# Order and shape of the weight loads, and routing merged with the experts' first product, in a transformer layer on eight cores

## Chip, cores and metric

One Trainium2 chip, all 8 cores, each of which computes one of the eight sequences of the batch; the cores don't talk to each other. The time of a run is that of the slowest core, in microseconds (us) on the device. Three runs of the kernel before were timed.

## What is computed

One layer: pre-norm causal attention with 16 heads of 128 and a model width of 2048 over 2048 tokens, and after it a feed-forward part in which every token goes to the one of 8 low-rank experts (rank 64) that its routing logits choose.

```python
def _L0_attn_ref(x, W_Q, W_K, W_V, W_O):
    q = jnp.einsum('bsd,hed->bhse', x, W_Q)
    k = jnp.einsum('bsd,hed->bhse', x, W_K)
    v = jnp.einsum('bsd,hed->bhse', x, W_V)
    scores = jnp.einsum('bhse,bhme->bhsm', q, k) * scale
    scores = jnp.where(causal, jnp.float32(-1000000000.0), scores)
    pattern = jax.nn.softmax(scores, axis=-1)
    z = jnp.einsum('bhsm,bhme->bhse', pattern, v)
    return jnp.einsum('bhse,hde->bsd', z, W_O)
def _L0_ffn_ref(x, A, B, Wr, br):
    logits = (x_flat @ Wr.T + br) / TEMPERATURE
    probs = jax.nn.softmax(logits, axis=-1)
    expert_idx = jnp.argmax(probs, axis=-1)
    expert_weight = jnp.max(probs, axis=-1)
    h = jnp.einsum('nd,erd->ner', x_flat, A)
    y = jnp.einsum('ner,eor->neo', h, B) * SCALING
    return sel * expert_weight[:, None]      # sel: y of expert_idx
x = x + _L0_attn_ref(_layernorm(x), ...)
x = x + _L0_ffn_ref(_layernorm(x), ...)
```

## The kernel before, in words

The work of each engine is written out by hand, in program order, with semaphores between the engines. It has three stages.

**Norm.** 16 tiles of 128 tokens of x are loaded by SyncE (`x_load`), their moments taken on VectorE, the scale worked out on GpSimd (`ln_scale`, three small instructions a tile), the norm applied on ScalarE, and TensorE transposes the tile (line 492) into `xnT`, which stays in SBUF as bf16. Between these transposes TensorE already makes V of head pair 0 (`v_unit`, line 371: 16 matmuls of 256 columns for a tile of 128 tokens) and K and Q of head 0 (`qk_unit`, line 382: 16 matmuls of 512 columns).

**Heads.** 256 steps, 16 for each head, one for each tile of queries, in the order `ORDER_A`: 15, 1, 14, 0, 13 and so on, so that long and short rows alternate. Step `seq` on TensorE is `scores(seq)` (lines 402 and 406), then the units that `units_at(h, k)` names, and, where `PVS` has one, the product of the probabilities with V for a pair of tiles (`pv`, lines 419 and 422). In heads 0 to 11 an even step makes a V unit of the next head pair, and an odd one a K or Q unit of the next head; the first V unit of pair 1 stands right behind the scores of step 0 of head 0, the first K unit of head 1 in step 1, and its first Q unit in step 9. VectorE takes the row maximum, ScalarE the exponential, VectorE multiplies by the inverse sum (`normalize`, line 595), and SyncE transposes the probabilities by DMA (`p_turn`, line 973, into `pT`) for `pv`.

**Output and experts.** For each tile of tokens, `out_proj` (line 444) for four blocks of 512 columns, the second norm, a DMA transpose into `gT` (`g_turn`), and then in `experts_in` 16 matmuls of 8 columns for the routing logits (line 457, weights `wrT`, result `r_bank`) and 16 of 512 columns for h of all experts (line 461, `faT`, `h_bank`). VectorE makes of the logits a mask with the expert's weight (`route`, lines 621 to 633, with one exponential on ScalarE, line 757), multiplies h by it (`h_evac`, line 640), TensorE transposes h (`experts_turn`, line 468) and multiplies by B (`experts_out`, line 481). In the loop over 13 tiles `out_proj(i + 2, 3)` stands between `experts_in(i)` and `experts_turn(i)`; the last three tiles have three blocks of `experts_out` of the tile before there.

GpSimd issues the loads of the weights, float32 in memory and bf16 in SBUF, so that the DMA casts. After three whole loads (`load_first`) the weights of K and Q come in 4 pieces for each head and matrix (`load_qk(n, q)`; n = 2 · head + 1 for Q; three buffers in turn, `wqk`), those of V in 8 pieces for a pair (`load_v(pair, q)`, two buffers, `wvp`), those of the output projection in 64 (`load_wo`). A piece of the kernel before is all 128 partitions with 512 float32 of each, so 2 KB read and 1 KB written a line. A buffer's first piece waits until its last user has finished: `load_qk(3, 0)`, Q of head 1, waits for K of head 0, whose buffer it takes. In the head stage every piece is tied to a step (`at_step`). This order is GpSimd's program order, and what stands behind a wait waits as well:

```python
for q in range(4):
    load_qk(3, q)
for q in range(8):
    load_v(1, q)
```

V units of a pair wait for all its 8 pieces (`wv_ld`), K and Q units for all 4 (`wqk_ld`).

Of the kernel before, what the change touches and what calls it, by code (L numbers as in the profile page):

```python
# [6 lines left out]
F32 = mybir.dt.float32  # L7
BF16 = mybir.dt.bfloat16
AF = mybir.ActivationFunctionType
ALU = mybir.AluOpType  # L10
# [3 lines left out]
D = 2048  # L14
NH = 16
NT = 16
DC = 16
NJ = 4
RK = 64
NE = 8  # L20
ER = 512
INVSQ = float(1.0 / np.sqrt(128.0))
MASKED = -1.0e9
# [136 lines left out]
def build_program():  # L160
    nc = bass.Bass("TRN2", target_bir_lowering=False, dynamic_dma_scratch_size=4096)
# [4 lines left out]
    wv_d = nc.dram_tensor("wv", [NH // 2, 128, 2 * D], F32, kind="ExternalInput").ap()  # L166
    wo_d = nc.dram_tensor("wo", [NH * 128, D], F32, kind="ExternalInput").ap()
    fa_d = nc.dram_tensor("fa", [128, DC * ER], F32, kind="ExternalInput").ap()
    fb_d = nc.dram_tensor("fb", [128, 4 * D], F32, kind="ExternalInput").ap()
    wr_d = nc.dram_tensor("wr", [128, DC * NE], F32, kind="ExternalInput").ap()  # L170
    br_d = nc.dram_tensor("br", [128, NE], F32, kind="ExternalInput").ap()
    fab_d = nc.dram_tensor("fab", [128, DC * ER], BF16).ap()
    fbb_d = nc.dram_tensor("fbb", [128, 4 * D], BF16).ap()
# [4 lines left out]
    with es:  # L178
        def sem(name):
            return es.enter_context(nc.semaphore(name))  # L180
# [3 lines left out]
        br_ld = sem("br_ld")  # L184
        wr_ld = sem("wr_ld")
        x_q = [sem(f"x_q{i}") for i in range(4)]
# [9 lines left out]
        wo_ld = sem("wo_ld")  # L196
# [52 lines left out]
        at_xn = region(64 * KB)  # L249
        at_wo = region(64 * KB)  # L250
# [8 lines left out]
        zin = put("zin", [128, 2, NH, 256], BF16, at_xn)  # L259
        faT = put("faT", [128, DC, ER], BF16, at_xn + 16 * KB)  # L260
        fbB = put("fbB", [128, 4, D], BF16, at_xn + 32 * KB)
        woT = put("woT", [128, NH, D], BF16, at_wo)
# [16 lines left out]
        xt = [put(f"xt{i}", [128, D], F32, at) for i, at in enumerate(  # L279
            (at_qkv[0] + 8 * KB, at_qkv[0], at_xn + 48 * KB, at_xn + 56 * KB, at_w + 12 * KB, at_p))]  # L280

# [25 lines left out]
        maskU = const("maskU", [128, 128], BF16, 256)  # L307
        wrT = const("wrT", [128, DC, NE], BF16, 256)
        br_sb = const("br_sb", [128, NE], F32, 32)
# [39 lines left out]
        y_bank = [acc[0][:, 0:512], acc[1][:, 0:512], sc[1][:, 0:512], sc[1][:, 512:1024]]  # L349
        h_bank = sc[2][:, 0:512]  # L350
        r_bank = sc[2][:, 512:512 + NE]

# [3 lines left out]
        def _(pe):  # L356
# [90 lines left out]
            def experts_in(i):  # L447
                pe.wait_ge(g_T[i % 2], 16 * (i // 2 + 1))
                if i == 0:
                    pe.wait_ge(wr_ld, 16)  # L450
                    pe.wait_ge(fa_ld, 128)
                    pe.wait_ge(s_exp, CHUNKS * NH)
                else:
                    pe.wait_ge(ht_ev, i)
                    pe.wait_ge(h_ev, i)
                for dc in range(DC):
                    mm = pe.matmul(r_bank, gT[:, i % 2, dc, :], wrT[:, dc, :],
                                   start=(dc == 0), stop=(dc == DC-1))
                mm.then_inc(r_mm, 1)
                for dc in range(DC):  # L460
                    mm = pe.matmul(h_bank, gT[:, i % 2, dc, :], faT[:, dc, :],  # L461
                                   start=(dc == 0), stop=(dc == DC-1))
                mm.then_inc(h_mm, 1)
# [74 lines left out]
        def _(dve):  # L538
# [96 lines left out]
            def h_evac(t):  # L635
                dve.wait_ge(h_mm, t + 1)
                if t:
                    dve.wait_ge(ht_mm, t)
                dve.wait_ge(dve_own, own[0])
                dve.tensor_tensor(hm[:], h_bank.rearrange("p (e r) -> p e r", e=NE),  # L640
                                  maskw[:].unsqueeze(2).broadcast_to([128, NE, RK]), op=ALU.mult).then_inc(h_ev, 1)

# [156 lines left out]
        def _(pool):  # L799
# [24 lines left out]
            def load_qk(n, q):  # L824
                if n >= 3 and q == 0:
                    pool.wait_ge(qk_mm, qk_last(n - 3))
                src = wq_d if n % 2 else wk_d
                pool.dma_start(out=wqk[:, n % 3, 4*q:4*q+4].rearrange("p c e -> p (c e)"),  # L828
                               in_=src[n // 2, :, 512*q:512*q+512]).then_inc(wqk_ld[n % 3], 16)

# [4 lines left out]
            def load_v(pair, q):  # L835
                if pair >= 2 and q == 0:
                    pool.wait_ge(v_mm, 16 * (pair - 1))
                pool.dma_start(out=wvp[pair % 2][:, 2*q:2*q+2].rearrange("p c e -> p (c e)"),
                               in_=wv_d[pair, :, 512*q:512*q+512]).then_inc(wv_ld[pair % 2], 16)

            def load_wo(i):
                if 56 <= i < 88:
                    c = (i - 56) // 2 * 512
                    dst, src = (fbb_d, fb_d) if i % 2 else (fab_d, fa_d)
                    pool.dma_start(out=dst[:, c:c+512], in_=src[:, c:c+512]).then_inc(f_cast, 16)
# [4 lines left out]
                h, c = piece // 4, piece % 4  # L850
                pool.dma_start(out=woT[:, h, c*512:c*512+512], in_=wo_d[h*128:(h+1)*128, c*512:c*512+512]).then_inc(wo_ld, 16)

# [48 lines left out]
            for t in range(4, NT):  # L901
                ln_scale(t)
                if t == 4:
                    load_first(0)
                    load_first(1)
                if t == 10:
                    load_first(2)
                    pool.dma_start(out=wrT[:].rearrange("p c e -> p (c e)"), in_=wr_d).then_inc(wr_ld, 16)
            for q in range(4):
                load_qk(3, q)  # L910
            for q in range(8):
                load_v(1, q)
            pieces = 0
# [41 lines left out]
        def _(sp):  # L955
# [37 lines left out]
            def load_fa(q):  # L993
                if q == 0:
                    sp.wait_ge(f_cast, 16 * 32)
                    sp.wait_ge(qk_mm, qk_count(15, 3))
                sp.dma_start(out=faT[:, 2*q:2*q+2, :].rearrange("p c e -> p (c e)"),
                             in_=fab_d[:, 1024*q:1024*q+1024]).then_inc(fa_ld, 16)

# [100 lines left out]
```

## Time and profile before

| | us |
|---|---|
| median of 3 runs | 1369.19 |
| lowest, highest | 1366.75, 1370.59 |
| profiled execution, its own time | 1364.33 |
| its span on the slowest core (core 7) | 1362.8 |
| spans of the eight cores | 1352.9 to 1362.8 |

The profiled execution's own time is 1.5 us more than its span on the slowest core, and 4.9 us below the median of the timed runs. A stage's rows are read on core 7. In a timeline, matmuls of one kind are drawn together, and the end of the group lies some 0.17 us beyond the start of the next one, since they are pipelined: what a group costs is the distance from its start to the next group's. "x16" is the number of instructions, and the bracket at the end of a row tells how long the engine stood idle before it and what ended that.

### The profile page before, as it was taken

How to read it: one execution, taken by the hardware profiler on the slowest of the kernel's cores; microseconds unless marked ns; L12 is line 12 of the kernel's file. 1: busy time of each engine (PE TensorE's matmuls, PEld its weight loads, DVE VectorE, ACT ScalarE, POOL GpSimd, SP SyncE). 2: the span in 40 equal slices, each digit the busy share in tenths (PEclk: the TensorE clock that was granted, in tenths of full speed). 3: DMA queues.
4: the chain of work that ended last, by engine and by line, in shares of the span. 5: the costliest groups of instructions: out<-in, count | busy, mean ns of one | idle time of the engine just before them, and what ended most of it. 6: DMA issues, size and time to landing. Idle time of an engine off the chain costs nothing.

```text
span 1362.8 us, 26133 instructions; the slowest of 8 cores (1352.9 to 1362.8 us)
## 1 busy us (share of the span) xinstructions
PE 1296.0 (95%) x8256; PEld 760.9 (56%) x8256; DVE 759.6 (56%) x1600; ACT 575.1 (42%) x1218; POOL 252.2 (19%) x523
## 2 busy tenths in 40 slices
PE   2896999999999999999999999998799999999998
PEld 2663666666666666666666654665444444444443
DVE  5742555555556555555555557555665444444445
ACT  2542555555555555555555556555442101101010
POOL 2212112121221212112111101100002213323122
PEclk9997999999999999999999999999999999999999
DMA  8915899898999998899898968955877978876853
GB/s 249 291 34 75 123 147 125 131 143 123 140 125 143 137 134 131 137 133 131 135 136 126 142 102 140 141 102 115 169 151 157 143 152 161 135 172 116 152 124 139
DMA packets 396148, 189.47 MB, mean 139 GB/s; under 512 B 329680, under 2 KB 379600, under 8 KB 393968
## 3 DMA queue, kind: packets, MB, share of 16 engines
q1 hardware_dynamic: 345920, 114.74, 49.1%
q0 software_dynamic: 50096, 73.07, 33.2%
q8 instruction: 71, 1.16, 0.4%
q14 instruction: 61, 0.50, 0.1%
HBM read 121.18 MB, written 28.84 MB: 110 GB/s over the span
## 4 chain that ended last, share of the span: by engine, by line
PE 84%; DMA 7%; DVE 3%; issue 2%; ACT 2%; POOL 1%; SPq 0%; DVEq 0%; ACTq 0%; POOLq 0%
PE acc L382 30%; PE acc L371 15%; PE sc L444 13%; PE sc L402 8%; PE acc L419 8%; PE sc L461 4%; PE acc L481 2%; PE sc L481 2%; DMA pT<-pbig 2%; DMA gT<-gb 2%; DMA xst<-x 2%; DVE negm L576 1%; ACT pbig L744 1%; PE sc L406 1%; DMA wqk<-wk 1%
## 5 line engine op out<-in xcount | busy, mean ns | idle before, releaser
L382 PE MATMUL acc<-xnT,wqk 128*128 128x512 bf16 x2048 | 467.2, 382 | 2.9 <-DMA wqk<-wk 2.9
L576 DVE TENSOR_REDUCE negm<-sc 128x1 f32<-128x1024 f32 (+7 forms) x256 | 241.7, 985 | 177.7 <-PE sc L402 155.1
L382 PEld LDWEIGHTS acc<-xnT,wqk 128*128 128x128 bf16 x2048 | 196.6, 99 | 224.6 <-issue 9.7
L371 PE MATMUL acc<-wvp,xnT 128*128 128x256 bf16 x2048 | 249.2, 276 | 11.1 <-DMA wvp<-wv 11.0
L744 ACT ACTIVATE pbig<-sc,nmx 128x1024 bf16<-128x1024 f32 (+7 forms) x256 | 234.8, 924 | 35.8 <-DVE nmx L579 35.6
L371 PEld LDWEIGHTS acc<-wvp,xnT 128*128 128x128 bf16 x2048 | 196.5, 99 | 42.3 <-issue 15.2
L444 PE MATMUL sc<-woT,zin 128*128 128x512 bf16 x900 | 204.0, 379 | 0.0
L402 PE MATMUL sc<-kT,qT 128*128 128x512 bf16 (+3 forms) x640 | 161.5, 350 | 12.9 <-ACT pbig L744 10.9
L715 ACT ACTIVATE vs<-acc 128x256 bf16<-128x256 f32 x128 | 49.1, 384 | 238.8 <-PE acc L371 238.5
L444 PEld LDWEIGHTS sc<-woT,zin 128*128 128x128 bf16 x900 | 87.8, 98 | 105.4 <-issue 0.3
L419 PE MATMUL acc<-pT,vs 128*128 128x256 bf16 x1024 | 133.5, 274 | 6.7 <-DMA pT<-pbig 3.8
L570 DVE TENSOR_REDUCE nmx<-sc 128x1 f32<-128x256 f32 (+7 forms) x128 | 96.6, 754 | 75.5 <-PE sc L406 75.4
L419 PEld LDWEIGHTS acc<-pT,vs 128*128 128x128 bf16 x1024 | 99.7, 98 | 31.8 <-issue 8.1
L602 DVE TENSOR_TENSOR xt<-sc,xt 128x512 f32<-128x512 f32 x60 | 41.4, 690 | 130.1 <-PE sc L444 122.2
L744 ACT ACTIVATE psmall<-sc,nmx 128x256 bf16<-128x256 f32 (+7 forms) x128 | 95.0, 743 | 23.0 <-DVE nmx L570 22.1
L402 PEld LDWEIGHTS sc<-kT,qT 128*128 128x128 bf16 x640 | 57.9, 98 | 57.7 <-issue 20.3
L752 ACT ACTIVATE gb<-xt,nmr,rstd 128x2048 bf16<-128x2048 f32 x16 | 33.5, 2093 | 133.6 <-POOL nmr L821 133.6
L595 DVE TENSOR_SCALAR pbig<-pbig,rinv 128x1920 bf16<-128x1920 bf16 (+7 forms) x128 | 81.7, 638 | 14.1 <-DVE rinv L590 0.6
L828 POOL DMA_DIRECT2D wqk<-wq x60 | 31.8, 530 | 218.7 <-ACT pbig L744 148.2
L725 ACT ACTIVATE kT<-acc 128x512 bf16<-128x512 f32 x64 | 38.2, 597 | 76.4 <-PE acc L382 76.4
L723 ACT ACTIVATE qT<-acc 128x512 bf16<-128x512 f32 x64 | 38.2, 597 | 73.8 <-PE acc L382 73.8
L588 DVE TENSOR_TENSOR ssum<-sums 128x1 f32<-128x1 f32 x128 | 20.0, 156 | 87.3 <-ACT pbig L744 86.9
(81 smaller groups left out, 1098.9 us busy)
## 6 DMA issues: line engine op xcount, KB each, us to landing
xst<-x SPq DMA_DIRECT2D x15, 1024.0 KB, 17.1
out<-xt POOLq DMA_DIRECT2D x60, 256.0 KB, 4.0
xt<-x POOLq DMA_DIRECT2D x52, 256.0 KB, 11.8
woT<-wo POOLq DMA_DIRECT2D x64, 128.0 KB, 5.2
wqk<-wq POOLq DMA_DIRECT2D x60, 128.0 KB, 4.0
zd<-zs SPq DMA_DIRECT2D x120, 64.0 KB, 2.5
wvp<-wv POOLq DMA_DIRECT2D x56, 128.0 KB, 3.5
wqk<-wk POOLq DMA_DIRECT2D x56, 128.0 KB, 4.0
```

What stands on the lines that cost most here:

```text
L371: mm = pe.matmul(acc[b][:, 0:256], xnT[:, j, dc, c:c+128], wvp[pair % 2][:, dc, :], start=(dc == 0), stop=(dc == DC-1))
L382: mm = pe.matmul(acc[b][:, 0:512], wqk[:, n % 3, dc, :], xnT[:, j, dc, :], start=(dc == 0), stop=(dc == DC-1))
L402: mm = pe.matmul(sc[n % 3][:, o:o+k1-k0], qT[h % 2][:, tile*128:(tile+1)*128], kT[h % 2][:, k0:k1], start=True, stop=(k1 < keys))
L419: pe.matmul(acc[b][:, 0:256], vs[(h // 2) % 2][:, blk, e0:e0+128], blocks[:, blk, :], start=(blk == 0), stop=False)
L444: mm = pe.matmul(o_bank(i, dmc), z, woT[:, h, dmc*512:(dmc+1)*512], start=(h == 0), stop=(h == NH-1))
L461: mm = pe.matmul(h_bank, gT[:, i % 2, dc, :], faT[:, dc, :], start=(dc == 0), stop=(dc == DC-1))
L481: mm = pe.matmul(y_bank[dmc], hmT[:, i % 2, q, :], fbB[:, q, dmc*512:(dmc+1)*512], start=(q == 0), stop=(q == 3))
L570: dve.tensor_reduce(nmx[:, r:r+1], sc[n % 3][:, 0:keys], axis=AX.X, op=ALU.max, negate=True).then_inc(s_max, 1)
L576: then_own(dve.tensor_reduce(negm[:, r, c:c+1], sc[n % 3][:, 0:min(1024, keys - 1024 * c)], axis=AX.X, op=ALU.max, negate=True))
L595: dve.tensor_scalar(rows, rows, rinv[:, q:q+1], None, op0=ALU.mult).then_inc(s_nrm, 1)
L715: act.activation(vs[pair % 2][:, tile, :], acc[bank_of[("v", pair, tile)]][:, 0:256], AF.Copy).then_inc(v_ev, 1)
L744: act.activation(p_rows(seq)[:, 1024*c:1024*c+w], sc[n % 3][:, 0:w], AF.Exp, bias=nmx[:, seq % 4:seq % 4 + 1], accum_out=sums[:, seq % 4, ...
```

## The change

1. GpSimd issues the 8 pieces of V of pair 1 ahead of the 4 pieces of Q of head 1.
2. The routing weights move into the experts' first matrix: `faT` is 520 columns wide, 256 of experts 0 to 3, 8 of the routing, 256 of experts 4 to 7. `experts_in` has 16 matmuls of 264 columns, which raise `r_mm`, and 16 of 256, which raise `h_mm`. The two halves lie in two banks of PSUM, and `h_evac` reads both. `wrT`, its load and its semaphore go.
3. The pieces of the weights of the heads are cut by partitions: 32 partitions with 2048 float32 of each, 8 KB read and 4 KB written a line. Their number, order and waits stay, as do their bytes.

Some tiles in SBUF move by 256 bytes with this.

```diff
-        faT = put("faT", [128, DC, ER], BF16, at_xn + 16 * KB)
+        faT = put("faT", [128, DC, EW], BF16, at_xn + 16 * KB)
...
-        h_bank = sc[2][:, 0:512]
-        r_bank = sc[2][:, 512:512 + NE]
+        h_low = sc[2][:, 0:HA]
+        h_high = sc[2][:, 512:768]
+        h_both = sc[2][:].rearrange("p (a x) -> p a x", a=2)[:, :, 0:256]
+        r_bank = sc[2][:, 256:HA]
...
                 for dc in range(DC):
-                    mm = pe.matmul(r_bank, gT[:, i % 2, dc, :], wrT[:, dc, :],
+                    mm = pe.matmul(h_low, gT[:, i % 2, dc, :], faT[:, dc, 0:HA],
                                    start=(dc == 0), stop=(dc == DC-1))
                 mm.then_inc(r_mm, 1)
                 for dc in range(DC):
-                    mm = pe.matmul(h_bank, gT[:, i % 2, dc, :], faT[:, dc, :],
+                    mm = pe.matmul(h_high, gT[:, i % 2, dc, :], faT[:, dc, HA:EW],
                                    start=(dc == 0), stop=(dc == DC-1))
                 mm.then_inc(h_mm, 1)
...
-                dve.tensor_tensor(hm[:], h_bank.rearrange("p (e r) -> p e r", e=NE),
-                                  maskw[:].unsqueeze(2).broadcast_to([128, NE, RK]), op=ALU.mult).then_inc(h_ev, 1)
+                dve.tensor_tensor(hm[:].rearrange("p (a e) r -> p a e r", a=2),
+                                  h_both.rearrange("p a (e r) -> p a e r", e=NE // 2),
+                                  maskw[:].rearrange("p (a e) -> p a e", a=2).unsqueeze(3).broadcast_to(
+                                      [128, 2, NE // 2, RK]), op=ALU.mult).then_inc(h_ev, 1)
...
-                pool.dma_start(out=wqk[:, n % 3, 4*q:4*q+4].rearrange("p c e -> p (c e)"),
-                               in_=src[n // 2, :, 512*q:512*q+512]).then_inc(wqk_ld[n % 3], 16)
+                pool.dma_start(out=wqk[32*q:32*q+32, n % 3].rearrange("p c e -> p (c e)"),
+                               in_=src[n // 2, 32*q:32*q+32, :]).then_inc(wqk_ld[n % 3], 16)
...
-                pool.dma_start(out=wvp[pair % 2][:, 2*q:2*q+2].rearrange("p c e -> p (c e)"),
-                               in_=wv_d[pair, :, 512*q:512*q+512]).then_inc(wv_ld[pair % 2], 16)
+                r, c = 32 * (q // 2), q % 2
+                pool.dma_start(out=wvp[pair % 2][r:r+32, 8*c:8*c+8].rearrange("p c e -> p (c e)"),
+                               in_=wv_d[pair, r:r+32, 2048*c:2048*c+2048]).then_inc(wv_ld[pair % 2], 16)
...
-                pool.dma_start(out=woT[:, h, c*512:c*512+512], in_=wo_d[h*128:(h+1)*128, c*512:c*512+512]).then_inc(wo_ld, 16)
+                pool.dma_start(out=woT[r:r+32, h, :], in_=wo_d[h*128+r:h*128+r+32, :]).then_inc(wo_ld, 16)
...
                     load_first(2)
-                    pool.dma_start(out=wrT[:].rearrange("p c e -> p (c e)"), in_=wr_d).then_inc(wr_ld, 16)
+            for q in range(8):
+                load_v(1, q)
             for q in range(4):
                 load_qk(3, q)
-            for q in range(8):
-                load_v(1, q)
```

GpSimd's order at the end of the norm stage. `vare`, `rstd` and `nmr` are the scale of the last tile, `wvp_52` is V's buffer for pair 1, `wqk<-wq` Q of head 1; the row after those is K of head 2. Before:

```order
L805 TENSOR_TENSOR vare<-mv,epsv 128x1
L807 TENSOR_TENSOR rstd<-vare,mhalf 128x1
L809 TENSOR_SCALAR nmr<-mv,rstd 128x1
L828 DMA wqk<-wq 128x512 x4
L838 DMA wvp_52<-wv 128x512 x8
L828 DMA wqk<-wk 128x512 x4
```

And changed:

```order
L807 TENSOR_TENSOR vare<-mv,epsv 128x1
L809 TENSOR_TENSOR rstd<-vare,mhalf 128x1
L811 TENSOR_SCALAR nmr<-mv,rstd 128x1
L841 DMA wvp_52<-wv 32x2048 x8
L830 DMA wqk<-wq 32x2048 x4
L830 DMA wqk<-wk 32x2048 x4
```

V's eight pieces stand right behind the last tile's scale, ahead of the four of Q with their wait, and each piece has 32 partitions.

TensorE's order around `experts_in` in the loop of the last stage, of one tile. `woT` rows are `out_proj`, `gT` is the normed tile. Before:

```order
L444 MATMUL sc<-woT,z_55 128x512
L457 MATMUL sc<-wrT,gT 128x8 x16
L461 MATMUL sc<-faT,gT 128x512 x16
L444 MATMUL sc<-woT,zin 128x512 x15
L444 MATMUL sc<-woT,z_55 128x512
L468 MATMUL sc<-idb,hm 128x128 x4
```

And changed:

```order
L445 MATMUL sc<-woT,z_55 128x512
L457 MATMUL sc<-faT,gT 128x264 x16
L461 MATMUL sc<-faT,gT 128x256 x16
L445 MATMUL sc<-woT,zin 128x512 x15
L445 MATMUL sc<-woT,z_55 128x512
L468 MATMUL sc<-idb,hm 128x128 x4
```

The number of matmuls stays; the eight routing columns have moved into the first sixteen, and the 512 columns of h are in two halves.

## Rows read from the trace of the kernel before

**Rows 1.** Head of the page, and busy time of each engine
```profile
span 1362.8 us, 26133 instructions; the slowest of 8 cores (1352.9 to 1362.8 us)
...
PE 1296.0 (95%) x8256; PEld 760.9 (56%) x8256; DVE 759.6 (56%) x1600; ACT 575.1 (42%) x1218; POOL 252.2 (19%) x523
```

**Rows 2.** Waits: engine, line, what ended them, us in total, times, longest
```profile
PE acc L371 <- DMA wvp<-wv: 11.0, 1, 11.0
```

**Rows 3.** Timeline of TensorE, steps 0 to 3 of head 0: start, us, instructions
```profile
109.99 0.22 PE L406 MATMUL sc<-maskU,idb 128*128 128x128 bf16 x1
121.19 3.57 PE L371 MATMUL acc<-wvp,xnT 128*128 128x256 bf16 x16 [10.99 <-DMA wvp<-wv]
...
124.88 4.22 PE L382 MATMUL acc<-xnT,wqk 128*128 128x512 bf16 x16
128.94 0.97 PE L402 MATMUL sc<-kT,qT 128*128 128x512 bf16 x4
...
129.80 1.91 PE L371 MATMUL acc<-wvp,xnT 128*128 128x256 bf16 x16
131.55 0.22 PE L402 MATMUL sc<-kT,qT 128*128 128x128 bf16 x1
...
135.12 0.92 PE L402 MATMUL sc<-kT,qT 128*128 128x512 bf16 x4
```

**Rows 4.** Timeline of GpSimd, end of the norm stage
```profile
85.56 0.26 POOL L809 TENSOR_SCALAR nmr<-mv,rstd 128x1 f32<-128x1 f32 x1 [0.17 <-POOL rstd L807]
105.13 2.21 POOL L828 DMA_DIRECT2D wqk<-wq  x4 [19.30 <-PE acc L382]
107.31 4.25 POOL L838 DMA_DIRECT2D wvp<-wv  x8
```

**Rows 5.** Windows: stretch, us; then after the engines PEclk, DMA share, GB/s
```profile
20.00:30.00 10.00, 6.84 (x48) 5.52 (x48) 5.92 (x11) 2.12 (x2) 1.74 (x5) 1.00 0.99 288
...
60.00:95.00 35.00, 33.84 (x314) 24.89 (x312) 23.02 (x35) 19.33 (x19) 7.18 (x20) 1.00 0.34 93
...
110.00:121.00 11.00, 0.21 (x2) 0.00 (x0) 2.34 (x3) 0.00 (x0) 1.56 (x3) 0.61 0.91 108
121.00:129.00 8.00, 7.81 (x35) 4.37 (x36) 1.50 (x4) 3.03 (x7) 1.06 (x2) 0.68 0.07 12
```

**Rows 6.** Timeline of TensorE, experts of one tile in the last stage
```profile
1113.52 0.55 PE L457 MATMUL sc<-wrT,gT 128*128 128x8 bf16 x16
1113.92 3.61 PE L461 MATMUL sc<-faT,gT 128*128 128x512 bf16 x16
1117.37 3.40 PE L444 MATMUL sc<-woT,zin 128*128 128x512 bf16 x15
```

**Rows 7.** Timeline of VectorE, the same tile: first of routing, its last, and `h_evac`
```profile
1115.19 0.15 DVE L621 TENSOR_TENSOR lg<-sc,br_sb 128x8 f32<-128x8 f32 x1
...
1116.70 0.29 DVE L633 TENSOR_SCALAR maskw<-msk,mtop,wsc 128x8 f32<-128x8 f32 x1
1117.78 0.69 DVE L640 TENSOR_TENSOR hm<-sc,maskw 128x512 bf16<-128x512 f32 x1 [0.79 <-PE sc L461]
```

**Rows 8.** Timeline of TensorE, two places with a wait around the experts
```profile
1070.83 0.54 PE L457 MATMUL sc<-wrT,gT 128*128 128x8 bf16 x16 [1.58 <-DMA gT<-gb]
...
1338.30 0.38 PE L468 MATMUL sc<-idb,hm 128*128 128x128 bf16 x4 [1.26 <-DVE hm L640]
```

**Rows 9.** DMA queues and landing times, heads 8 to 12 (600 to 823 us)
```profile
q1 hardware_dynamic: 73920, 19.34, 55.5%
q0 software_dynamic: 10083, 9.18, 34.6%
...
pT<-pbig SPq DMA_TRANSPOSE x31, 5.7
```

**Rows 10.** Timeline, head 4: transpose of tile 14 of the queries, product that reads it
```profile
421.61 2.36 SPq L973 DMA_TRANSPOSE pT<-pbig  x1
...
431.34 1.80 PE L419 MATMUL acc<-pT,vs 128*128 128x256 bf16 x15
```

**Rows 11.** Waits of TensorE in heads 11 to 13 (800 to 900 us)
```profile
PE acc L419 <- DMA pT<-pbig: 1.7, 3, 0.7
```

More of the change, by code:

```diff
@@ L21 @@
 ER = 512
+EW = ER + NE
+HA = ER // 2 + NE
 INVSQ = float(1.0 / np.sqrt(128.0))
@@ L167, in build_program @@
     wo_d = nc.dram_tensor("wo", [NH * 128, D], F32, kind="ExternalInput").ap()
-    fa_d = nc.dram_tensor("fa", [128, DC * ER], F32, kind="ExternalInput").ap()
+    fa_d = nc.dram_tensor("fa", [128, DC * EW], F32, kind="ExternalInput").ap()
     fb_d = nc.dram_tensor("fb", [128, 4 * D], F32, kind="ExternalInput").ap()
-    wr_d = nc.dram_tensor("wr", [128, DC * NE], F32, kind="ExternalInput").ap()
     br_d = nc.dram_tensor("br", [128, NE], F32, kind="ExternalInput").ap()
-    fab_d = nc.dram_tensor("fab", [128, DC * ER], BF16).ap()
+    fab_d = nc.dram_tensor("fab", [128, DC * EW], BF16).ap()
     fbb_d = nc.dram_tensor("fbb", [128, 4 * D], BF16).ap()
@@ L184, in build_program @@
         br_ld = sem("br_ld")
-        wr_ld = sem("wr_ld")
         x_q = [sem(f"x_q{i}") for i in range(4)]
@@ L247, in region @@
             return at
-        at_xn = region(64 * KB)
+        at_xn = region(64 * KB + 256)
         at_wo = region(64 * KB)
@@ L259, in build_program @@
         zin = put("zin", [128, 2, NH, 256], BF16, at_xn)
-        faT = put("faT", [128, DC, ER], BF16, at_xn + 16 * KB)
-        fbB = put("fbB", [128, 4, D], BF16, at_xn + 32 * KB)
+        faT = put("faT", [128, DC, EW], BF16, at_xn + 16 * KB)
+        fbB = put("fbB", [128, 4, D], BF16, at_xn + 32 * KB + 256)
         woT = put("woT", [128, NH, D], BF16, at_wo)
@@ L279, in build_program @@
         xt = [put(f"xt{i}", [128, D], F32, at) for i, at in enumerate(
-            (at_qkv[0] + 8 * KB, at_qkv[0], at_xn + 48 * KB, at_xn + 56 * KB, at_w + 12 * KB, at_p))]
+            (at_qkv[0] + 8 * KB, at_qkv[0], at_xn + 48 * KB + 256, at_xn + 56 * KB + 256, at_w + 12 * KB, at_p))]
         def p_rows(seq):
@@ L307, in build_program @@
         maskU = const("maskU", [128, 128], BF16, 256)
-        wrT = const("wrT", [128, DC, NE], BF16, 256)
         br_sb = const("br_sb", [128, NE], F32, 32)
@@ L449, in experts_in @@
                 if i == 0:
-                    pe.wait_ge(wr_ld, 16)
                     pe.wait_ge(fa_ld, 128)
@@ L837, in load_v @@
                     pool.wait_ge(v_mm, 16 * (pair - 1))
-                pool.dma_start(out=wvp[pair % 2][:, 2*q:2*q+2].rearrange("p c e -> p (c e)"),
-                               in_=wv_d[pair, :, 512*q:512*q+512]).then_inc(wv_ld[pair % 2], 16)
+                r, c = 32 * (q // 2), q % 2
+                pool.dma_start(out=wvp[pair % 2][r:r+32, 8*c:8*c+8].rearrange("p c e -> p (c e)"),
+                               in_=wv_d[pair, r:r+32, 2048*c:2048*c+2048]).then_inc(wv_ld[pair % 2], 16)
             def load_wo(i):
                 if 56 <= i < 88:
-                    c = (i - 56) // 2 * 512
-                    dst, src = (fbb_d, fb_d) if i % 2 else (fab_d, fa_d)
-                    pool.dma_start(out=dst[:, c:c+512], in_=src[:, c:c+512]).then_inc(f_cast, 16)
+                    w, dst, src = (512, fbb_d, fb_d) if i % 2 else (EW, fab_d, fa_d)
+                    c = (i - 56) // 2 * w
+                    pool.dma_start(out=dst[:, c:c+w], in_=src[:, c:c+w]).then_inc(f_cast, 16)
                     return
@@ L849, in load_wo @@
                 piece = i if i < 56 else i - 32
-                h, c = piece // 4, piece % 4
-                pool.dma_start(out=woT[:, h, c*512:c*512+512], in_=wo_d[h*128:(h+1)*128, c*512:c*512+512]).then_inc(wo_ld, 16)
+                h, r = piece // 4, 32 * (piece % 4)
+                pool.dma_start(out=woT[r:r+32, h, :], in_=wo_d[h*128+r:h*128+r+32, :]).then_inc(wo_ld, 16)
             def load_z(j, q):
@@ L997, in load_fa @@
                 sp.dma_start(out=faT[:, 2*q:2*q+2, :].rearrange("p c e -> p (c e)"),
-                             in_=fab_d[:, 1024*q:1024*q+1024]).then_inc(fa_ld, 16)
+                             in_=fab_d[:, 2*EW*q:2*EW*q+2*EW]).then_inc(fa_ld, 16)
             def load_fb(q):
@@ L1086 @@
     br = np.asarray(L0_ffn_br, dtype=np.float32).reshape(1, NE)
+    fa = fa.transpose(2, 1, 0)
+    wr = wr.transpose(2, 1, 0)
+    half = ER // 2
     shared = {
@@ L1091 @@
         "wo": np.ascontiguousarray(wo.transpose(0, 2, 1).reshape(NH * 128, D)),
-        "fa": np.ascontiguousarray(fa.transpose(2, 1, 0).reshape(128, DC * ER)),
+        "fa": np.ascontiguousarray(np.concatenate([fa[:, :, :half], wr, fa[:, :, half:]], axis=2).reshape(128, DC * EW)),
         "fb": np.ascontiguousarray(fb.transpose(1, 3, 0, 2).reshape(128, 4 * D)),
-        "wr": np.ascontiguousarray(wr.transpose(2, 1, 0).reshape(128, DC * NE)),
         "br": np.ascontiguousarray(np.broadcast_to(br, (128, NE))),
```

## Prediction

> **What bounds the kernel now.** I read the head of the page first. TensorE is busy for 1296.0 of 1362.8 us, 95% of the span on the slowest core, and no other engine passes 56% [rows 1]. So a change gives time in two ways only: it ends one of TensorE's idle stretches, or it shortens TensorE's own work where that runs without a gap. The waits of TensorE come next. One of them happens once and is long: the first V unit of pair 1 waits 11.0 us for its weights [rows 2]. The timeline of TensorE shows where: the scores of step 0 of head 0 end at about 110.2, and V begins at 121.19 [rows 3]. The timeline of GpSimd shows why. It is done with the norm's last scale at 85.8, then stands for 19.3 us until TensorE has made K of head 0, issues Q's four pieces at 105.13 and only then V's eight from 107.31 on [rows 4]. V's pieces need nothing that happens in those 19.3 us; they stand behind Q's wait. The windows add the clock: in the idle stretch and the 8 us behind it the granted clock is 0.61 and 0.68 of full speed, elsewhere 1.00 [rows 5]. Last, the last stage: there TensorE runs nearly without a gap, so each of its matmuls counts.
>
> **Part 1, V ahead of Q.** The eight pieces are issued from 85.8 and are needed at 110.2, 24.4 us later. Before, twelve pieces of this size took 16.1 us from first issue to the end of the wait (105.13 to 121.19) [rows 3, 4]; eight are two thirds of that, 10.7 us. They land near 97, and would be in time at twice that. The DMA engines have room there: their share is 0.34 from 60 to 95 us, against 0.91 while the twelve pieces ran [rows 5]. So the idle 10.99 us go. With them goes what the low clock cost: from V at 121.19 to the scores at 128.94 it is 7.75 us for a V unit, a short score and a K unit, and at full clock, from 129.80 to 135.12, 5.32 us [rows 3]. Of the difference of 2.43, 0.06 is the shorter score of the second stretch; 2.37 are the clock's, which falls from its upper to its lower level while TensorE stands idle and is back by 129. Together 13.4 us, and all of it lies on TensorE, so the end moves by as much.
>
> Q's four pieces keep their wait and their issue time of 105.1, as they are now first behind it. They are used in step 9 of head 0. Steps 2 and 3 together run from 128.94 to 135.12 [rows 3], 3.1 us a step, so step 9 comes some 28 us behind the scores of step 0, and the cover is over 25 us for a landing in some 6. In the new place V's pieces have no wait of their own, and delay no scale, as they stand behind the last one.
>
> **Part 2, routing in the experts' matrix.** Now a tile costs 1113.52 to 1113.92, 0.40 us, for the sixteen matmuls of 8 columns, and 1113.92 to 1117.37, 3.45 us, for sixteen of 512: 3.85 us [rows 6]. For sixteen of 256 columns, each with its own weights, the V unit from 129.80 to 131.55 gives 1.75 us [rows 3]. Two halves are 3.50, and 8 more columns on 256 add 3% of one, 0.055: 3.555 us. That is 0.295 us less for a tile. The number of weight loads stays at 32.
>
> The logits now come later, at the end of the first half: 1113.52 + 1.80 + 0.17 = 1115.5, while VectorE came to them at 1115.19. Its routing takes 1.80 us from `lg` to the end of `maskw` [rows 7], so it ends at 1117.3, just when h is ready (1113.52 + 3.555 + 0.17 = 1117.25); `h_evac`, 0.69 us, ends at 1118.1, and the transposes need it only after another block of `out_proj`, at 1120.5. The new wait is hidden by 2.4 us. In the last three tiles the cover is twelve matmuls of 512, 2.6 us, and still 1.4 us are left. `h_evac` reads the same 512 values from two banks; I cost that at nothing, under the same cover.
>
> Two tiles give nothing. The second waits 1.58 us for its transposed input, and TensorE will only be there 0.3 earlier because of the first; and the first of the last three waits 1.26 us for `hm` behind ScalarE, which the halves don't move [rows 8]. Fourteen tiles by 0.295 are 4.1 us. The bounds: if the split cost nothing and the 8 columns neither, 0.40 us a tile, 5.6 us; if each of the sixteen matmuls more of h cost, beyond its columns, the 25 ns that a routing matmul costs now (0.40 us by 16), 0. I take 4.1, as the V units are of just this shape.
>
> **Part 3, pieces by partitions.** Weights travel on GpSimd's queue (q0), the transposes of the probabilities on SyncE's (q1). In heads 8 to 12 they take 34.6% and 55.5% of the sixteen engines, so 90% together, and a transpose of the longer rows lands 5.7 us after its issue [rows 9]. TensorE doesn't wait for them: in head 4 the transpose of tile 14 is issued at 421.61, lands near 427.3, and its product starts at 431.34 [rows 10]; 4 us of cover. Only in heads 11 to 13 the cover is used up: 3 waits, 1.7 us [rows 11]. Weights land long before use. So shorter weight traffic gives between 0 and 1.7 us, and longer traffic costs nothing up to those 4 us. No row shows the new shape, 8 KB read for 4 KB written on 32 partitions, beside transposes. I take 0, since 623 us of full DMA load pass without one wait, and keep -1.7 and the case of slower transposes for the range. Issuing costs GpSimd about 0.53 us a piece (4.25 for 8 [rows 4]), off the path in any case.
>
> The windows say of the twelve pieces that they moved 108 GB/s at a DMA share of 0.91 [rows 5]: the engines were nearly full at that rate. The Trainium skill (SBUF — State Buffer, Door 1: The DMA port swizzle) speaks against the change: 32 neighbouring partitions reach 8 of the 16 ports, where 128 reach all, and it gives 189 against 328 GB/s for 1 MiB. By it a piece could be written half as fast; its 189 lies above the 108 seen here, so the sum would stay, but its rule is the fourth rival.
>
> **Sum.** 13.4 + 4.1 + 0 = 17.5 us. The profiled execution took 1364.33 us, 1.5 more than its span, and would take 1346.8. The median of the runs is 4.9 us above it, and gives 1369.2 - 17.5 = **1351.7 us**.
>
> **Rivals.**
> *The forecast*, 0.68: about 1348 to 1355 with the scatter of the runs (1366.75 to 1370.59).
> *The second part fails*, 0.12: the half-width matmuls or the later logits eat the 4.1, or a little more. For it: the logits meet a margin of only 0.05 us at VectorE. Against: the V units' price. At zero gain 1355.8, at as much loss 1359.9.
> *The lines relieve the DMA*, 0.15: fewer, longer lines take less of the engines, transposes land sooner, the 1.7 us in heads 11 to 13 go, and 1 to 2 us of later low clock with them: 1348.
> *Slower transposes*, 0.05, the one on the other side. Place: the DMA engines in heads 0 to 13, some 770 us. If a byte of weights takes 1.5 times the engine time, q0 needs 51.9%, with q1 107.4%: the stage becomes DMA-bound, TensorE waits at `pv`, and 770 us grow by 7.4%, 57 us: 1409. Engines are full from a factor of 1.29 on, and the kernel is slower than before from 1.35, where 2.3% of 770 us eat the 17.5. For it: 90% are taken already. Against: the loads of x, lines of 8 KB of float32, move 288 GB/s at a share of 0.99 [rows 5], while the pieces with their 2 KB read twice the 108 GB/s that they write, 216, at 0.91. Longer lines cost the engines less a byte there, not more, though on 128 partitions. By the skill's ports alone the factor could reach 2, which is 190 us more.
>
> That part 1 doesn't do what it says would need V's pieces to take over 24.4 us, 2.3 times the 10.7; this comes only with the last rival.
>
> **How the numbers follow.** 1351.7 is the likeliest case's. The range goes from 1346, the relief with a run at the lower edge of the scatter, to 1359, most of the failed second part; outside lie the slower transposes and the edges. 0.3%, or 4.1 us, is about what a measurement can tell from no change; 1365.1 and below is faster. All cases but the fourth are there, with 0.03 left for a failure of more than one part: faster 0.92, same 0.03, slower 0.05.
>
> **What would show it.** In the profile after, TensorE's wait for `wvp` is gone, V of pair 1 starts within 0.3 us of the mask's matmul near 110, at clock 1.00, and GpSimd's eight `wvp` rows start at 85.8. A tile's two expert groups take 1.80 and 1.75 us, and no wait for `hm` appears but the one near 1320. The transposes' landing time stays within 1 us of 5.7. Wrong would be: a wait for `wqk` in step 9 of head 0, waits of line 419 for `pT` in heads 1 to 10, or an expert tile of 3.85 us or more.

## The result and the profile after

The changed kernel is faster: ratio 0.991 to the kernel before, 95% interval 0.9883 to 0.9937, so 12.3 us of 1370.5 (8.6 to 16.0). The medians of all executions are 1359.6 us and, of the kernel before beside it, 1370.51. In some executions the cores of a die run at a lower clock; they are left out of every ratio here, which is why a ratio is given and not a difference of medians. In a second series the ratio was 0.9898 (0.9865 to 0.9932), 14 us. The forecast was 17.5 us, ratio 0.987. Of the 1369.2 us that it started from, the ratio 0.991 makes 1356.9, where 1351.7 was forecast with a range of 1346 to 1359.

The profiled execution took 1353.89 us; its slowest core is now core 1, with the page's head:

```profile
span 1352.3 us, 26131 instructions; the slowest of 8 cores (1341.2 to 1352.3 us)
...
PE 1288.1 (95%) x8256; PEld 777.7 (58%) x8256; DVE 760.4 (56%) x1600; ACT 575.0 (43%) x1218; POOL 244.1 (18%) x522
```

**Part 1.** The timelines of GpSimd and, below, of TensorE on core 1 at the start of the heads, which answer to [rows 3, 4]:

```profile
84.84 3.99 POOL L841 DMA_DIRECT2D wvp<-wv  x8 [0.17 <-issue]
103.95 1.94 POOL L830 DMA_DIRECT2D wqk<-wq  x4 [15.13 <-PE acc L383]
```

```profile
108.82 0.22 PE L407 MATMUL sc<-maskU,idb 128*128 128x128 bf16 x1
108.88 1.91 PE L372 MATMUL acc<-wvp,xnT 128*128 128x256 bf16 x16
...
110.79 3.62 PE L383 MATMUL acc<-xnT,wqk 128*128 128x512 bf16 x16
114.24 0.97 PE L403 MATMUL sc<-kT,qT 128*128 128x512 bf16 x4
```

V follows the mask's matmul by 0.06 us, without a wait. V, a short score and K take 108.88 to 114.24, 5.36 us, where it was 7.75. The granted clock of the 12 us around them is 1.00. Both halves of the term are there, 11 us of idle time and 2.4 of clock.

**Part 2.** The timeline of TensorE for one tile of the experts, which answers to [rows 6]:

```profile
1106.99 1.96 PE L457 MATMUL sc<-faT,gT 128*128 128x264 bf16 x16
1108.80 1.91 PE L461 MATMUL sc<-faT,gT 128*128 128x256 bf16 x16
1110.54 3.40 PE L445 MATMUL sc<-woT,zin 128*128 128x512 bf16 x15
```

1.81 and 1.74, together 3.55 us, as worked out. The one wait for `hm` that was expected to stay, and to grow by 0.3, is 1.57 us, at 1328.69.

**Part 3, and what is missing.** The waits of TensorE on core 1 (engine, line, what ended them, us, times, longest):

```profile
PE sc L403 <- ACT pbig L746: 11.8, 14, 2.3
PE acc L420 <- DMA pT<-pbig: 10.5, 5, 4.7
PE acc L420 <- DMA pT<-psmall: 2.0, 1, 2.0
```

Waits for transposes of the probabilities are 12.5 us here, where core 1 of the kernel before had 4.4; in the mean over the cores they grew from 4.7 to 9.4. The longest stands in step 2 of head 13, in the timeline of TensorE. It is shown with the next product behind it:

```profile
862.15 2.08 PE L420 MATMUL acc<-pT,vs 128*128 128x256 bf16 x9 [4.69 <-DMA pT<-pbig]
...
869.39 0.93 PE L420 MATMUL acc<-pT,vs 128*128 128x256 bf16 x7
```

The idle time is not all that it costs. The granted clock from 862.15 to 866 is 0.50, and from this product to the next it is 7.24 us, where core 4, which does not wait there, takes 4.60 (853.92 to 858.52): 2.6 us more.

The number of matmuls names the product: a pair of query tiles p has 2p + 1 of them, so x9 is p = 4, tiles 9 and 8. These tiles are made in steps 12 and 14 of a head, and the product runs in step 2 of the next. Steps 12 to 15 are also the ones in which GpSimd issues eight pieces of woT, two a step. The timeline of GpSimd and SyncE shows them together:

```profile
842.47 1.46 POOL L854 DMA_DIRECT2D woT<-wo  x3 [0.78 <-ACT psmall L746]
...
845.45 3.42 SPq L975 DMA_TRANSPOSE pT<-psmall  x1
846.23 1.08 POOL L854 DMA_DIRECT2D woT<-wo  x2 [2.29 <-ACT pbig L746]
847.57 0.97 POOL L854 DMA_DIRECT2D woT<-wo  x2 [0.26 <-issue]
...
849.02 3.92 SPq L975 DMA_TRANSPOSE pT<-pbig  x1
853.10 5.91 SPq L975 DMA_TRANSPOSE pT<-psmall  x1
```

The transpose at 849.02 is tile 8's. The chain of waits has it 12.88 us in flight, and the product waits for it; the issue of the next one, of tile 6, takes 5.91 us. In the kernel before the same issue in head 12 takes 1.2 to 3.0 us on the eight cores. The view of DMA queues shows no relief either: q0's share is 32.9% on core 1, where it was 32.8%, though its packets went from 50096 to 27296.

```profile
q0 software_dynamic: 27296, 73.07, 32.9%
```

### The profile page after: what moved, and what is told of

It is laid out like the page before. It is cut to its first block, busy times and chain, and to the rows that moved or that the text cites. A ratio compares the mean times of both kernels' runs of the same rounds, so it can differ in the third digit from the quotient of the medians.

```text
span 1352.3 us, 26131 instructions; the slowest of 8 cores (1341.2 to 1352.3 us)
## 1 busy us (share of the span) xinstructions
PE 1288.1 (95%) x8256; PEld 777.7 (58%) x8256; DVE 760.4 (56%) x1600; ACT 575.0 (43%) x1218; POOL 244.1 (18%) x522
## 3 DMA queue, kind: packets, MB, share of 16 engines
q0 software_dynamic: 27296, 73.07, 32.9%
## 4 chain that ended last, share of the span: by engine, by line
PE 84%; DMA 8%; DVE 3%; issue 2%; ACT 2%; SPq 1%; POOL 0%; DVEq 0%; ACTq 0%; POOLq 0%
PE acc L383 31%; PE acc L372 14%; PE sc L445 14%; PE acc L420 8%; PE sc L403 8%; DMA pT<-pbig 3%; PE acc L481 2%; PE sc L481 2%; PE sc L457 2%; PE sc L461 2%; DMA gT<-gb 2%; DMA xst<-x 2%; DVE negm L576 1%; ACT pbig L746 1%; PE sc L407 1%
## 5 line engine op out<-in xcount | busy, mean ns | idle before, releaser
L372 PE MATMUL acc<-wvp,xnT 128*128 128x256 bf16 x2048 | 245.7, 273 | 0.1
L420 PE MATMUL acc<-pT,vs 128*128 128x256 bf16 x1024 | 134.0, 274 | 13.0 <-DMA pT<-pbig 10.5
L420 PEld LDWEIGHTS acc<-pT,vs 128*128 128x128 bf16 x1024 | 99.8, 98 | 38.8 <-issue 14.7
```

What stands on the lines that cost most here:

```text
L372: mm = pe.matmul(acc[b][:, 0:256], xnT[:, j, dc, c:c+128], wvp[pair % 2][:, dc, :], start=(dc == 0), stop=(dc == DC-1))
L420: pe.matmul(acc[b][:, 0:256], vs[(h // 2) % 2][:, blk, e0:e0+128], blocks[:, blk, :], start=(blk == 0), stop=False)
```

## The experiments

Two measures are used. The ratio to the kernel before, timed beside each, has an interval of some 0.2 to 0.4% to either side, so neighbours among the variants are not told apart by it. The second is the sum over the eight cores of TensorE's waits for transposes up to 900 us in the profiled execution, split into the product x9 and all the others (mostly x15, x13 and x11 of head 12). The last column is the range over the cores of the longest time that one transpose took from issue to landing. These columns come from one execution of each kernel, and the changed kernel, which has two, shows what one is worth: its waits of x9 near 860 us are 37.8 us in the first and 14.9 in the second, those of all the heads 42.3 and 34.5. So a difference such as 16 against 21 is not told apart, one such as 6 against 34 is.

| kernel | ratio (95%) | x9, us (longest) | others, us (longest) | longest landing, us |
|---|---|---|---|---|
| before | 1 | 1.7 (0.9) | 9.9 (1.3) | 9.0 to 11.0 |
| part 1 alone | 0.9905 (0.988 to 0.9931) | 3.8 (2.2) | 21.8 (3.0) | 9.1 to 11.6 |
| part 2 alone | 0.9948 (0.9928 to 0.9969) | 1.5 (1.0) | 9.7 (1.2) | 9.5 to 13.5 |
| part 3 alone | 1.0009 (0.9987 to 1.0032) | 25.7 (8.2) | 3.6 (1.0) | 9.2 to 17.7 |
| parts 1 and 2 | 0.9877 (0.9856 to 0.9898) | 6.0 (1.9) | 19.3 (3.1) | 9.6 to 11.7 |
| changed | 0.991 (0.9883 to 0.9937) | 42.3 (7.0) | 6.7 (1.4) | 10.6 to 15.8 |
| changed, again | 0.9898 (0.9865 to 0.9932) | 34.5 (9.4) | 5.4 (0.9) | 10.3 to 17.1 |
| changed, woT old | 0.9885 (0.9868 to 0.9901) | 17.7 (4.6) | 5.4 (0.7) | 9.9 to 14.2 |
| changed, K, Q, V old | 0.9895 (0.9878 to 0.9912) | 15.5 (7.1) | 20.0 (3.4) | 10.0 to 16.1 |
| changed, last eight spread | 0.9875 (0.9857 to 0.9892) | 16.2 (4.6) | 9.4 (1.6) | 9.5 to 14.7 |
| parts 1 and 2, last eight spread | 0.99 (0.9884 to 0.9916) | 2.3 (1.2) | 37.6 (6.7) | 9.3 to 13.3 |
| woT old, last eight spread | 0.987 (0.9839 to 0.99) | 4.6 (1.5) | 15.4 (2.2) | 8.9 to 13.3 |
| changed, spread in every head | 0.9904 (0.9882 to 0.9926) | 0 | 43.2 (5.0) | 9.7 to 11.7 |
| changed, every fourth partition | 0.9894 (0.9854 to 0.9934) | 21.1 (7.7) | 7.7 (1.1) | 9.8 to 17.2 |

### Each part alone

Part 1 alone is the kernel before with the two loops exchanged:

```diff
             for q in range(8):
                 load_v(1, q)
+            for q in range(4):
+                load_qk(3, q)
```

(The loop of four stood ahead.)

> The kernel before with part 1 alone: V of pair 1 issued ahead of Q of head 1, weights in the old pieces, routing apart. In the changed kernel TensorE waits 4.7 us (core 1) for a transpose of the probabilities near 862 us, where the kernel before waits 0.6. Theory A (the long lines of the weight pieces hold the transposes up in the burst of eight woT pieces at the end of head 12): with the old lines this wait stays under 1.5 us on every core, the wait for wvp is gone, and the time falls by 13.4 us, 0.2 either way of a ratio of 0.990. Theory B (the earlier start of the heads shifts transposes against that burst, and the shape has no part in it): the wait of 4 to 7 us appears here too, and the time falls by 8 to 10 us only, ratio 0.993 to 0.994.

Ratio 0.9905, 13.0 us: the full term, as theory A wants, and the wait for `wvp` is gone on every core. But the wait at x9 is 2.2 us on core 1, above the 1.5 of theory A, and those near 820 us (x15) grew to 3.0 at the longest. Both are below the 4 of theory B. So the earlier start makes the waits around head 12 longer, though not by the 4 to 7 us looked for.

Part 2 alone has the diff of `experts_in`, `h_evac` and `faT` as printed above, with the old loads.

> The kernel before with part 2 alone, the routing in the experts' matrix. Both theories: an expert tile costs 3.55 us in place of 3.85, fourteen tiles give 4.1 us, ratio 0.997; the waits for transposes near 860 us stay as before, under 1 us each, and the wait of 11 us for wvp stays. If the loads of fa with 520 columns, which share the cast's queue, disturb the heads, the time would be unchanged or longer.

The ratio is 0.9948, 7.1 us (4.2 to 9.9), above the 4.1 forecast. A tile takes 1115.01 to 1116.81 for its first half and some 1.74 for the second, so TensorE saves what was worked out; the waits for transposes are those of before. In the profiled executions the last stage, from the first matmul of line 457 to the end of the span, takes 311.6 us in the mean over the cores before and 306.1 with part 2 alone, 5.5 us less, and with part 1 there already it shrinks from 311.3 to 306.8, 4.5 less. That is near the 4.1; the stage of the heads takes the same time. Where the rest of the 7.1 comes from isn't shown.

Part 3 alone has the three changed `dma_start` of the pieces.

> The kernel before with part 3 alone, the pieces by partitions with 8 KB lines. Theory A: waits of line 419 for transposes of 4 to 7 us near 870 us appear on most cores, and the time grows by 3 to 6 us, ratio 1.002 to 1.004. Theory B: waits there stay near the 1.7 us of before, and the time is within 1 us of before, ratio 1.000. If longer lines relieved the engines, the wait for wvp would shrink from 11 us by 1 to 2 and the time with it.

The time is unchanged within 0.3%, and yet not because nothing happens: at x9 the waits are 25.7 us in place of 1.7, and one of them is 8.23 us (timeline of TensorE, core 1):

```profile
879.25 2.08 PE L419 MATMUL acc<-pT,vs 128*128 128x256 bf16 x9 [8.23 <-DMA pT<-pbig]
```

At the other products they fell from 9.9 to 3.6. And the wait for `wvp`, which stays without part 1, shrank from 10.3 us in the mean over the cores (8.5 to 12.1) to 8.0 (6.9 to 9.1), as the last sentence of the expectation had it. So effects of opposite sign lie under the unchanged time, for each core 3.0 us more at x9 and 0.8 and 2.3 us less at the other two. The 2.3 us can't be had in the changed kernel, where part 1 has ended that wait.

The changed kernel without part 3 has the old `dma_start` of the pieces:

> The changed kernel without part 3: parts 1 and 2 with the old pieces of 128 partitions and 2 KB lines. Theory A: the full 17.5 us of the forecast, ratio 0.987, faster than the changed kernel by 4 to 6 us, and no wait for a transpose above 1.5 us before 900 us. Theory B: as the changed kernel, ratio 0.991, with a wait of 4 to 7 us near 860 us.

0.9877, or 16.8 us, near the forecast's 17.5. No landing takes over 11.7 us, where the changed kernel has 15.8. Six waits are above the 1.5 us of theory A, 3.06 the longest, so that its limit failed, and none reaches the 4 of theory B.

### Which of the pieces

The changed kernel with woT alone in its old pieces:

```diff
-                h, r = piece // 4, 32 * (piece % 4)
-                pool.dma_start(out=woT[r:r+32, h, :], in_=wo_d[h*128+r:h*128+r+32, :]).then_inc(wo_ld, 16)
+                h, c = piece // 4, piece % 4
+                pool.dma_start(out=woT[:, h, c*512:c*512+512], in_=wo_d[h*128:(h+1)*128, c*512:c*512+512]).then_inc(wo_ld, 16)
```

> The changed kernel with woT's pieces alone in their old shape (128 partitions, 2 KB lines); K, Q and V keep the 8 KB lines. Theory A (woT's eight pieces in a burst at the end of head 12, with long lines, hold up the transposes): waits for transposes between 800 and 900 us fall from a mean of 5.6 us over the cores (7.0 us the longest single one) to about 3 us with none above 3.1, as without part 3, and the ratio is near 0.988. Theory C (the long lines hold up transposes wherever they run, woT or not): the waits stay over 4 us in the mean, ratio 0.990 to 0.991.

The other way round, `load_qk` and `load_v` of before in the changed kernel:

> The changed kernel with K's, Q's and V's pieces in their old shape; woT keeps the 8 KB lines. Theory A: the waits between 800 and 900 us stay at a mean of 5 to 6 us with single ones of 5 to 7, ratio near 0.991. Theory C: they fall by half, as most of the traffic has short lines again, ratio 0.989.

Where K, Q and V have short lines (parts 1 and 2; K, Q, V old), the other products wait for some 20 us over the cores; where they have long ones, for 5 to 7. So the long lines of K, Q and V do relieve the transposes, by 13 to 14 us over eight cores, 1.7 a core. At x9 the long lines cost: with both kinds long the waits are 34 to 42 us, with either kind alone 16 to 18, with neither 6. Theory A named woT alone, but here each kind has a part.

The limits of the two theories, over 800 to 900 us, decide less. With woT old the mean is 2.8 us a core, as theory A wants and against the over 4 of theory C, but three waits (4.6, 4.3 and 4.1) lie above the 3.1 that A set. With K, Q and V old it is 3.6 us, below the 5 to 6 of theory A; C's half of 5.6 would be 2.8. The changed kernel itself has 5.6 there in one execution and 2.5 in the other, so that this mean of one execution can't separate them.

### The burst

The last eight pieces are issued one a step, in the changed kernel and in parts 1 and 2 with the old pieces:

```diff
                         if h < 12:
                             load_v(h // 2 + 2, 4 * (h % 2) + k - 4)
+                        elif h == 12:
+                            load_wo(pieces)
+                            pieces += 1
...
-                    elif pieces < 88 or (h >= 12 and pieces < 96):
+                    elif h == 12:
+                        load_wo(pieces)
+                        pieces += 1
+                    elif pieces < 88:
```

(The last branch goes on with two pieces as before.)

> The changed kernel, all three parts, with the last eight woT pieces of head 12 spread: one in each of the steps 4 to 7 and 12 to 15 in place of two in each of 12 to 15. Theory A: with no burst, no wait for a transpose above 1.5 us between 800 and 900 us, mean under 1.5 us, and the time is 4 to 5 us below the changed kernel's, ratio 0.987 to 0.988. Theory C, or a theory in which the start of the heads decides: the waits stay above 3 us, ratio 0.990 to 0.991.

> Parts 1 and 2 with the old pieces, and the last eight woT pieces spread as in the run before. Theory A: what is left of waits between 800 and 900 us in the kernel without part 3 (3.0 us in the mean, 3.1 the longest) goes too; 1350.6 us less 1 to 2, ratio 0.986. Theory C: the same. If those waits come from the transposes alone and not from the burst, they stay and the ratio is 0.988.

In both, no core waits at x9 near 860 us any more: the burst is a cause of that wait. The 16.2 us at x9 that the table has for the changed kernel with its last eight spread all lie before 600 us, in heads whose bursts stayed. Its mean of 1.2 us between 800 and 900 us is what theory A wants, and the longest wait there, 1.64 at x13, is just above its limit. The median, 1349.14 us, is the lowest of that series of four kernels, by less than their intervals. With short lines the pieces that moved to steps 4 to 7 came with a wait at x15 of 4.5 to 6.7 us on five cores, where the longest had been 3.06, and the time was no better than without the spread, against theory A. On core 1 (timeline of TensorE; the granted clock from 824 to 828 is 0.54):

```profile
824.80 3.17 PE L420 MATMUL acc<-pT,vs 128*128 128x256 bf16 x15 [6.71 <-DMA pT<-pbig]
```

Then the combination: woT in short lines and its last eight spread, K, Q and V in long ones.

> Parts 1 and 2, the 8 KB lines for K, Q and V, woT in the old pieces of 2 KB lines, and the last eight woT pieces spread over steps 4 to 7 and 12 to 15 of head 12. Theory D (two separate places: the product of the ninth-longest rows, x9, whose transposes fly beside woT's eight pieces of steps 12 to 15, waits when these pieces come in a burst or in long lines; the product x15 of head 12, whose transposes fly beside K's pieces and whatever stands in steps 4 to 7, waits when those lines are short): neither wait passes 1 us on any core, no wait before 800 us above 0.6, and the ratio is 0.986 to 0.987, the best of all. Theory E (which core waits and where is chance of the moment, the waits have no fixed cause): single waits of 3 us and more on some cores again, ratio 0.988 to 0.990.

The ratio is 0.987, the lowest of all, but its interval takes in seven others. x15 waits 0.9 us at most, as theory D wants. x9 no longer waits near 860; its 4.6 us are four waits of 0.6 to 1.5 before 800, three of them above the 0.6 that D allows. And x13 waits up to 2.2 us, which D did not name. Theory E's single waits of 3 us and more did not come.

All of woT's pieces and the casts spread, one in steps 3, 7, 11 to 14 and two in 15:

```diff
-                    elif pieces < 88 or (h >= 12 and pieces < 96):
-                        load_wo(pieces)
-                        load_wo(pieces + 1)
-                        pieces += 2
+                    for _ in range((k >= 12) + (k % 4 == 3)):
+                        if pieces < 88 or (h >= 12 and pieces < 96):
+                            load_wo(pieces)
+                            pieces += 1
```

(It stands behind the chain of `elif`, whose last branch it replaces, so that it also acts in steps 3, 7 and 11.)

> The changed kernel, all three parts, with woT's pieces and the casts of fa and fb spread in every head: one in each of the steps 3, 7, 11, 12, 13 and 14 and two in step 15, in place of two in each of 12 to 15. Theory D: the scattered waits at x9 before 800 us (1.1 and 3.2 on core 1 of the changed kernel, 1.2 to 4.6 in the spread one) go to under 1 us, as does the one near 860; ratio 0.986 to 0.987. Theory E: they stay, and the ratio is 0.988 or more.

x9 waits nowhere, on no core, and the longest landing is 11.7 us with the same long lines that made 15 to 17. But x15 and x11 now wait, 43.2 us over the cores, up to 5.02 on core 5:

```profile
845.66 2.51 PE L420 MATMUL acc<-pT,vs 128*128 128x256 bf16 x11 [5.02 <-DMA pT<-pbig]
```

The time, 0.9904, is that of the changed kernel. Theory D was right on x9 and wrong on the time, as it did not have the waits at x11 and x15. That x11 reads the transpose of tile 10, which SyncE issues at 835.56 and which takes 9.8 us to land; the piece that moved to step 11 is issued at 835.99. So the spreads took the wait from one product and brought one at another, whose transposes fly beside the moved pieces.

### Lines or partitions

```diff
-                pool.dma_start(out=woT[r:r+32, h, :], in_=wo_d[h*128+r:h*128+r+32, :]).then_inc(wo_ld, 16)
+                pool.dma_start(out=woT[r:128:4, h, :], in_=wo_d[h*128+r:h*128+128:4, :]).then_inc(wo_ld, 16)
```

with r = piece % 4, and the same for K, Q and V.

> The changed kernel with the same pieces count, bytes and 8 KB lines, but each piece takes every fourth partition (q, q + 4, and so on) in place of 32 neighbours. Line length theory (two long lines in each DMA engine hold the transposes' lines up): nothing changes, waits of 5 to 7 us at x9 near 860 us on most cores, ratio 0.991. Theory of the partitions (by the Trainium skill, SBUF — State Buffer, Door 1, 32 neighbours share 8 ports, while every fourth partition reaches all 16): the waits fall to those of the kernel without part 3, 3 us in the mean of 800 to 900 us, ratio 0.988, and woT pieces of 6.2 us median land sooner.

woT's pieces land in a median of 5.1 to 5.6 us on the eight cores, with 32 neighbours in 5.5 to 6.5 and 5.4 to 6.7 (the two executions of the changed kernel), and with the old pieces of all partitions in 4.7 to 5.4 in the kernel before, but in 5.0 to 6.9 with part 1 alone. The Trainium skill (SBUF — State Buffer, Door 1: The DMA port swizzle) has 32 neighbours on 8 of the 16 ports and all 128 partitions on 16; the direction agrees with it, the scatter of the old pieces leaves it weakly shown. The waits at x9 are 21.1 us, below both executions of the changed kernel, and the mean between 800 and 900 us is the 3.0 of the second theory; the changed kernel's own second execution has 2.5 there. One wait is 7.72 us (core 5), one landing took 17.2.

So which partitions a piece takes has a part at most; the long waits don't need neighbours. The ratio, 0.9894 (0.9854 to 0.9934), tells nothing apart.

> The changed kernel itself again, unchanged, beside the others on this chip. All theories: ratio 0.991, within 0.002, and waits of 4 us and more at x9 near 860 us on at least three cores. Theory E alone would let them be elsewhere or absent.

The ratio is 0.9898, and again ten waits are at x9, this time eight of them before 800 us, and only two near 860, of 9.36 and 5.5. Three cores were looked for there, and two have it. On which core and in which head the wait falls changes from one execution to the next, so theory E is right on that; that the long ones fall at x9 doesn't change.

## Why the prediction came out as it did

The time lies in the stated range, but not for the reason that the range was given for: its upper part stood for a failure of part 2, which came as forecast or better, and what fell short was part 3, for which the range had only the DMA-bound case beyond it. That the shortfall fitted into the margin is luck.

**Part 1, 13.4 us: right.** The idle time, the clock and the new start are there as worked out, and part 1 alone gave 13.0 us.

**Part 2, 4.1 us: right in its mechanism**, 3.55 us a tile; alone it measured 7.1, and 4.1 is just outside its interval (4.2 to 9.9). Parts 1 and 2 alone add up to 20.1 and together give 16.8. The last stage itself became 4.5 and 5.5 us shorter, so the mechanism accounts for about the 4.1.

**Part 3, 0 us: this is the step that failed.** The sentence was "longer traffic costs nothing up to those 4 us", and the 4 us were read at the product of tiles 15 and 14 [rows 10]. (Those rows are of head 5, not of head 4.) The rows of another product were as near and say something else. In the kernel before (core 7, timeline of SyncE, then of TensorE), tile 8 of head 4 is transposed beside woT's pieces and used in step 2 of head 5:

```profile
406.63 3.32 SPq L973 DMA_TRANSPOSE pT<-pbig  x1
```

```profile
417.12 1.15 PE L419 MATMUL acc<-pT,vs 128*128 128x256 bf16 x9
```

The DMA view of that microsecond gives its time to landing:

```profile
pT<-pbig SPq DMA_TRANSPOSE x1, 8.8
```

It lands at 415.4, and the cover, the time between landing and use, is 1.7 us. For tile 8 of head 12 it was gone: that transpose had the longest landing of the core, 10.5 us, and a wait of 0.6 stood behind it. Head 12 is the one without V units, and has the same transposes in less time: from its x9 to the next one are 50.4 us (816.6 to 867.0), where it was 57.4 (359.7 to 417.1). With both kinds of long lines the longest landing is 13.6 to 17.1 us on six cores in one execution and on five in the other, and the cover fails by up to 7 and 9 us. Against parts 1 and 2 alone the waits before 900 us grew from 25.3 to 49.0 and 39.9 us over eight cores, 1.8 to 3.0 us a core, and the one of 4.7 us shown above cost another 2.6 us by the clock. By the ratios (0.9877 against 0.991 and 0.9898) part 3 takes 3 to 4.5 us on top of parts 1 and 2, but the intervals overlap and the kernels were timed in different series: the waits are shown, their price in time is not clear of the scatter.

**The rivals.** "The lines relieve the DMA" was half right: K's, Q's and V's do, by 1.7 us a core, at x15 and x11, and in part 3 alone the twelve pieces behind the wait for `wvp` came 2.3 us sooner; but q0's share did not fall, which was its reason. "Slower transposes" named the right place, `pv` in the heads, and the wrong size and reason: its point was engines that are full, but q0's share stayed at 32.9%. What grew is not the sum of the traffic but the time of single transposes in a burst. The forecast had set as a sign against itself "waits of line 419 for pT in heads 1 to 10"; they came, 1.08 us at 174 and 3.19 at 522 on core 1 (line 420 in the changed kernel). The other sign, a landing time within 1 us of 5.7, held at 5.4: it is a median, and does not see the few long ones.

**Why a long line beside a transpose is dear** is only argued. The trace shows SyncE's issue of tile 6's transpose at 5.91 us in the burst, where it was 1.2 to 3.0, so its queue is held up. By the queue views of core 1, 32.8% of 16 engines over 1359.7 us and 50096 packets make a mean of 0.14 us a packet of q0 before, and 32.9% and 27296 packets 0.26 us after, while one of q1 takes 0.03. The Trainium skill (DMA: Bandwidth & Descriptors, Queues, rings and completion order) says that an engine changes between queues only at the end of a packet. By that rule the transposes would stand longer behind each packet of q0, but no run isolates this. Nor is the length of the lines alone enough: without the burst the same lines gave no landing above 11.7 us. Open as well: why the earlier start alone (part 1) raises the other waits in head 12 from 9.9 to 21.8 us.

**Versions that beat the kernel before by more**: parts 1 and 2 with the old pieces (0.9877), the changed kernel with the last eight pieces spread (0.9875), and the same with woT in old lines (0.987) are each below the changed kernel's 0.991 and 0.9898. Their intervals overlap with it, so that they beat the changed kernel too is likely and not shown; among them no difference is shown.

## What to carry to other kernels

Issue what has no wait ahead of what has one, on every in-order queue: that gave 13 us here for two exchanged loops, and with the idle stretch went the 2.4 us of low clock behind it. Before the shape of a transfer is changed, find for every consumer of the other queue the smallest distance between landing and use, and at that place, not the mean landing, since medians hardly moved here (5.5 to 5.4 us on core 1) while the longest grew from 11.0 to 15.8. And when transfers are spread, ask whose data fly beside the new places: all four spreads took away the wait at x9 near 860 us, and two of them came with waits of 5.0 and 6.7 us at other products.

## Not expected of the hardware

A queue's share of the DMA engines stayed the same (32.8 to 32.9% on core 1) when its lines became four times as long and its packets fell from 50096 to 27296: here the share followed the bytes, which stayed at 73.07 MB, and not the count. GpSimd's issue of a piece fell from 0.53 to 0.49 us. And a matmul of 256 columns with its own weights costs half of one of 512 to within 2% (1.74 against 3.45 us for sixteen), so that splitting one to make room for a few columns was nearly free here.
